# Normalisation moved from GpSimd to VectorE, and two PSUM banks each for queries and keys

### Which function is being tuned?

```python
def ffn(x):                                  # gate_w [8,1024], expert_w [8,1024,1024]
    logits = x @ gate_w.T
    w, sel = top_k(logits, 2); w = softmax(w, axis=1)
    w_full = zeros(n, 8).at[arange(n)[:, None], sel].add(w)
    expert_out = einsum('nc,edc->ned', x, expert_w)      # all 8 experts, dense
    return einsum('ne,ned->nd', w_full, expert_out)

def attn(x):                                 # 16 heads of 64
    q = exp(-(x @ Wq + bq)**2 / 2)
    k = exp(-(x @ Wk + bk)**2 / 2)
    v = x @ Wv + bv
    coeff = sum(q * k, axis=-1, keepdims=True)           # per head
    return (coeff * v) @ Wo + bo

x = x + 0.5 * ffn(layernorm(x))
x = x + attn(layernorm(x))
x = x + 0.5 * ffn(layernorm(x))
```

### What does the change do?

It has two parts. In `ln_chain` the last part is always on VectorE, whatever `use_gp` says. In the query and key loop the queries alternate between banks 0 and 2 and the keys between banks 1 and 3, the intermediate results alternate between the two halves of `yec`, and every wait for a buffer looks two steps back instead of one.

```diff
--- before.py
+++ after.py
@@ -290,19 +290,18 @@
         drain("se")
         bcv_done = inc("se", lambda s: s.copy(St.mrbb[:, :], B1[:, 0:T]), "se")
         drain("se")
-        wait("ve" if not use_gp else "gp", "se", bcv_done)
-        ap_eng, ap_sem = ("gp", "gq") if use_gp else ("ve", "ve")
+        wait("ve", "se", bcv_done)
         y_pair = {}
         for cp in range(NCH // 2):
             pp = cp % 2
             sv = sa[:, 2 * cp * T:(2 * cp + 2) * T].rearrange("p (h n) -> p h n", h=2)
             yv = yec[:, pp * 2 * T:(pp + 1) * 2 * T].rearrange("p (h n) -> p h n", h=2)
-            op(ap_eng, lambda E, _s=sv, _y=yv: E.tensor_sub(
+            op("ve", lambda v, _s=sv, _y=yv: v.tensor_sub(
                 _y, _s, St.mrbb[:, :].unsqueeze(1).to_broadcast([128, 2, T])))
-            drain(ap_eng)
-            y_pair[cp] = (ap_sem, inc(ap_eng, lambda E, _s=sv, _y=yv: E.tensor_mul(
-                _s, _y, St.rbb[:, :].unsqueeze(1).to_broadcast([128, 2, T])), ap_sem))
-            drain(ap_eng)
+            drain("ve")
+            y_pair[cp] = inc("ve", lambda v, _s=sv, _y=yv: v.tensor_mul(
+                _s, _y, St.rbb[:, :].unsqueeze(1).to_broadcast([128, 2, T])), "ve")
+            drain("ve")
             if cp % 2 == 1:
                 yield
         St.st["y_pair"] = y_pair
@@ -315,7 +314,7 @@
         logits_done = None
         for c in range(NCH):
             if c % 2 == 0:
-                wait_tok("pe", y_pair[c // 2])
+                wait("pe", "ve", y_pair[c // 2])
             fn = lambda tt, _c=c: tt.matmul(
                 B2[0:8, 0:T], Wg[:, _c * NE:(_c + 1) * NE],
                 sa[:, _c * T:(_c + 1) * T],
@@ -486,7 +485,7 @@
         for idx in range(min(NWB, 16)):
             load_for(idx)
 
-        wait_tok("pe", y_done)
+        wait("pe", "ve", y_done)
         qk_done = {}
         se_prev = {}
         se_q = {}
@@ -497,50 +496,58 @@
             wait_tok("pe", blk_loaded[(t, qb)])
             wait_tok("pe", blk_loaded[(t, kb)])
             for dj in (2 * j2, 2 * j2 + 1):
-                if dj >= 1:
-                    wait("pe", "se", q_read[dj - 1])
+                qbk = (B0, St.B[2])[dj % 2]
+                kbk = (B1, St.B[3])[dj % 2]
+                s2 = (dj % 2) * 4 * T
+                if dj >= 2:
+                    wait("pe", "se", q_read[dj - 2])
                 for c in range(NCH):
-                    fn = lambda tt, _c=c, _dj=dj, _i=pos[qb]: tt.matmul(
-                        B0[:, 0:T], lhs(_i, _c, _dj), sa[:, _c * T:(_c + 1) * T],
+                    fn = lambda tt, _c=c, _dj=dj, _i=pos[qb], _bk=qbk: tt.matmul(
+                        _bk[:, 0:T], lhs(_i, _c, _dj), sa[:, _c * T:(_c + 1) * T],
                         start=(_c == 0), stop=(_c == NCH - 1))
                     if c == NCH - 1:
                         qmm = inc("pe", fn, "pe")
                     else:
                         op("pe", fn)
-                if dj >= 1:
-                    wait("pe", "ve", k_read[dj - 1])
+                if dj >= 2:
+                    wait("pe", "ve", k_read[dj - 2])
                 for c in range(NCH):
-                    fn = lambda tt, _c=c, _dj=dj, _i=pos[kb]: tt.matmul(
-                        B1[:, 0:T], lhs(_i, _c, _dj), sa[:, _c * T:(_c + 1) * T],
+                    fn = lambda tt, _c=c, _dj=dj, _i=pos[kb], _bk=kbk: tt.matmul(
+                        _bk[:, 0:T], lhs(_i, _c, _dj), sa[:, _c * T:(_c + 1) * T],
                         start=(_c == 0), stop=(_c == NCH - 1))
                     if c == NCH - 1:
                         kmm = inc("pe", fn, "pe")
                     else:
                         op("pe", fn)
                 wait("se", "pe", qmm)
-                if dj >= 1:
-                    wait("se", "ve", qk_done[dj - 1])
-                q_read[dj] = inc("se", lambda s, _dj=dj: s.activation(
-                    yec[:, 0:T], B0[:, 0:T], ACT.Square,
+                if dj >= 2:
+                    wait("se", "ve", qk_done[dj - 2])
+                q_read[dj] = inc("se", lambda s, _dj=dj, _bk=qbk, _o=s2: s.activation(
+                    yec[:, _o:_o + T], _bk[:, 0:T], ACT.Square,
                     bias=Bias[:, 0 * 8 + _dj:0 * 8 + _dj + 1]), "se")
                 drain("se")
-                op("se", lambda s: s.activation(yec[:, T:2 * T], yec[:, 0:T], ACT.Exp, scale=-0.5))
+                op("se", lambda s, _o=s2: s.activation(
+                    yec[:, _o + T:_o + 2 * T], yec[:, _o:_o + T], ACT.Exp, scale=-0.5))
                 drain("se")
                 wait("ve", "pe", kmm)
-                if dj >= 1:
-                    wait("ve", "se", se_prev[dj - 1])
-                k_read[dj] = inc("ve", lambda v, _dj=dj: v.tensor_scalar(
-                    yec[:, 2 * T:3 * T], B1[:, 0:T], Bias[:, 1 * 8 + _dj:1 * 8 + _dj + 1], None, ALU.add), "ve")
+                if dj >= 2:
+                    wait("ve", "se", se_prev[dj - 2])
+                k_read[dj] = inc("ve", lambda v, _dj=dj, _bk=kbk, _o=s2: v.tensor_scalar(
+                    yec[:, _o + 2 * T:_o + 3 * T], _bk[:, 0:T],
+                    Bias[:, 1 * 8 + _dj:1 * 8 + _dj + 1], None, ALU.add), "ve")
                 drain("ve")
-                sq_done = inc("ve", lambda v: v.tensor_mul(
-                    yec[:, 2 * T:3 * T], yec[:, 2 * T:3 * T], yec[:, 2 * T:3 * T]), "ve")
+                sq_done = inc("ve", lambda v, _o=s2: v.tensor_mul(
+                    yec[:, _o + 2 * T:_o + 3 * T], yec[:, _o + 2 * T:_o + 3 * T],
+                    yec[:, _o + 2 * T:_o + 3 * T]), "ve")
                 wait("se", "ve", sq_done)
-                se_prev[dj] = inc("se", lambda s: s.activation(
-                    yec[:, 3 * T:4 * T], yec[:, 2 * T:3 * T], ACT.Exp, scale=-0.5), "se")
+                se_prev[dj] = inc("se", lambda s, _o=s2: s.activation(
+                    yec[:, _o + 3 * T:_o + 4 * T], yec[:, _o + 2 * T:_o + 3 * T],
+                    ACT.Exp, scale=-0.5), "se")
                 drain("se")
                 wait("ve", "se", se_prev[dj])
-                qk_done[dj] = inc("ve", lambda v, _dj=dj: v.tensor_mul(
-                    sc[:, _dj * T:(_dj + 1) * T], yec[:, T:2 * T], yec[:, 3 * T:4 * T]), "ve")
+                qk_done[dj] = inc("ve", lambda v, _dj=dj, _o=s2: v.tensor_mul(
+                    sc[:, _dj * T:(_dj + 1) * T], yec[:, _o + T:_o + 2 * T],
+                    yec[:, _o + 3 * T:_o + 4 * T]), "ve")
                 yield
             blk_free[qb] = C["pe"]
             blk_free[kb] = C["pe"]
```

### Where does the old version spend its time?

The page is one execution under the profiler, slowest core; times in us unless marked ns, Lnnn a source line. Parts: engine busy times, 40 slices in busy tenths (PEclk is TensorE's granted clock), DMA queues, the critical chain, the costliest instruction groups (busy, mean ns, idle before and its releaser), DMA issues.

```text
span 3154.5 us, 58020 instructions; the slowest of 8 cores (3147.0 to 3154.5 us)
## 1 busy us (share of the span) xinstructions
PE 2636.6 (84%) x22240; PEld 2079.9 (66%) x22240; DVE 842.8 (27%) x1792; ACT 526.3 (17%) x1201; POOL 1344.0 (43%) x1187
## 2 busy tenths in 40 slices
PE   0029869997899969998799978999699987999789
PEld 0018647785578747786577856787477865788568
DVE  0012432223321332224322143122422243222430
ACT  0011221102211121112211031111211112110310
POOL 1015235561455425552355514553255523555155
PEclk9999989999999989999899999999899999999999
DMA  9960220104101140103201041011401032010400
GB/s 145 185 164 1 93 95 28 55 1 131 57 28 54 41 134 15 71 12 108 81 28 55 1 148 41 28 55 54 134 11 72 1 108 81 28 41 1 161 28 28
DMA packets 48316, 205.21 MB, mean 65 GB/s; under 512 B 6040, under 2 KB 6040, under 8 KB 42928
## 3 DMA queue, kind: packets, MB, share of 16 engines
q1 hardware_dynamic: 43920, 176.20, 16.1%
q0 software_dynamic: 4128, 25.30, 5.2%
HBM read 201.61 MB, written 25.17 MB: 72 GB/s over the span
## 4 chain that ended last, share of the span: by engine, by line
PE 71%; DVE 8%; DMA 5%; POOLq 5%; issue 3%; ACT 3%; DVEq 1%; another core or an unknown queue 1%; POOL 1%; ACTq 0%; SPq 0%
PE P L435 54%; POOLq L118 5%; PE P L571 4%; PE P L503 3%; PE P L513 2%; DVE yecB L300 2%; DMA Wab<-w_attn 2%; PE P L611 2%; PE P L252 2%; PE P L224 1%; DMA Wexp<-w_exp 1%; DMA w_attn_bf<-Wab 1%; DVEq L118 1%; PE P L396 1%
## 5 line engine op out<-in xcount | busy, mean ns | idle before, releaser
L435 PE MATMUL P<-yecA,Wexp 128*128 128x256 bf16 x8192 | 934.8, 273 | 10.7 <-POOL yecA L425 8.9
L435 PE MATMUL P<-yecB,Wexp 128*128 128x256 bf16 x8192 | 921.1, 273 | 0.0
L435 PEld LDWEIGHTS P<-yecA,Wexp 128*128 128x128 bf16 x8192 | 784.8, 98 | 142.4 <-issue 51.4
L435 PEld LDWEIGHTS P<-yecB,Wexp 128*128 128x128 bf16 x8192 | 790.1, 98 | 118.1 <-issue 27.4
L425 POOL TENSOR_TENSOR yecA<-SAA,SCA 128x512 bf16<-128x512 bf16 x512 | 590.2, 1157 | 578.0 <-PE P L435 416.4
L425 POOL TENSOR_TENSOR yecB<-SAB,SCB 128x512 bf16<-128x512 bf16 x512 | 590.8, 1158 | 386.9 <-PE P L435 381.5
L453 DVE TENSOR_TENSOR XT<-XT,P 128x512 f32<-128x512 f32 x128 | 79.3, 682 | 652.1 <-PE P L435 652.1
L300 POOL TENSOR_TENSOR yecB<-SAB,mrbbB 128x512 bf16<-128x512 bf16 x32 | 36.8, 1151 | 399.8 <-ACT mrbbB L291 396.0
L224 PE MATMUL P<-SAA,onescol 128*1 128x256 bf16 x192 | 25.8, 278 | 207.0 <-DVE SAA L211 206.4
L224 PEld LDWEIGHTS P<-SAA,onescol 128*1 128x1 bf16 x192 | 14.5, 84 | 216.4 <-issue 212.6
L503 PE MATMUL P<-SAB,Wab 128*128 128x256 bf16 x512 | 77.5, 301 | 91.2 <-POOL SAB L303 73.1
(11 more groups left out here) (133 smaller groups left out, 2105.1 us busy)
## 6 DMA issues: line engine op xcount, KB each, us to landing
Wab<-w_attn_bf SPq DMA_DIRECT2D x256, 512.0 KB, 4.1
Wexp<-w_exp POOLq DMA_DIRECT2D x8, 2048.0 KB, 50.1
XT<-x_in SPq DMA_DIRECT2D x16, 1024.0 KB, 5.0
x_out<-XT SPq DMA_DIRECT2D x16, 1024.0 KB, 4.1
Wab<-w_attn POOLq DMA_DIRECT2D x16, 512.0 KB, 10.7
w_attn_bf<-Wab SPq DMA_DIRECT2D x16, 512.0 KB, 9.1
id<-c_id POOLq DMA_DIRECT2D x1, 32.0 KB, 2.7
IND<-c_ind POOLq DMA_DIRECT2D x1, 32.0 KB, 2.8
```

The lines of the kernel that those rows point to most:

```text
L435: fn = lambda tt, _e=e, _c=c, _dj=dj, _p=pp, _h=half, _bk=bank, _lo=lo: tt.matmul(_bk[:, _lo:_lo + T], Wexp[:, ((_e * NCH + _c) * D + _dj ...
```

### What were the times without the change?

| | before |
|---|---|
| time, two runs | 3159.07 and 3225.44 us, median 3192.26 us |
| the profiled execution's own time | 3156.08 us |
| its span on the slowest core | 3154.5 us (the cores: 3147.0 to 3154.5 us) |
| mean granted TensorE clock, by core | 0.968 to 0.972 |
| TensorE matmul busy | 2636.6 us, 84% of the span |
| GpSimd busy | 1344.0 us, 43% |
| VectorE busy | 842.8 us, 27% |
| ScalarE busy | 526.3 us, 17% |
| chain that ended last | TensorE 71%, VectorE 8%, DMA 5%, GpSimd's queue 5%, ScalarE 3% |

### What was predicted before the run?

TensorE sets the time, waiting for GpSimd's apply and for ScalarE to empty the query bank; 70 us (apply), 25 us (banks) and 16 us (clock) make 111 us off 3159 us, predicting 3045 us, range 2995 to 3105 us.

### Faster or slower?

Run time went down by 2.7%.

The kernel after took 3072.59 us (median of 11 runs) and the kernel before 3159.67 us (median of 10). The ratio is 0.9734, with a 95% interval of 0.971 to 0.9757. The medians, here and in the experiments, contain some runs in which one half of the chip was disturbed; the ratios leave those out, so that a ratio can differ from the quotient of the medians. The profiled execution of after took 3064.65 us, its span is 3062.9 us on the slowest core (the cores: 3053.1 to 3062.9 us), and the mean granted clock by core is 0.981 to 0.984. The span is 91.6 us shorter than that of before.

A forecast was written before the change was run, and what follows sets the result against it.

The forecast's parts named there:

- The direction: Whole kernel: faster, 3045 us against 3159 us; chance of faster by over 2% 0.86, of within 2% 0.12.
- the main term: Start of B's attention and A's gate: apply on VectorE saves 4.5 and 4.3 us a pair, 70 us over eight.
- VectorE was not slowed by GpSimd: Moved apply: GpSimd is otherwise idle there, so VectorE needs about 0.5 us a step, 4.0 us for eight.
- The feared loss: Running attention phase: VectorE's wait for the broadcast mean holds up evacuations, 128 us lost; chance of slower by over 2% 0.02.
- The strongest case for a slower kernel: 16 layer norm chains: TensorE stands still 8 us in each, 128 us lost against 70 saved, about 3215 us; chance 0.02.
- the term for the query and key loops: Query and key loops: two banks remove TensorE's 25.7 us of waits for ScalarE to empty the query bank, counted as 25 us.
- the limit behind it: Query and key loops: ScalarE's own work, the other stream's squares among it, is nearly as long as the matmuls.
- the 16 that were counted on: Clock after the pauses at B's attention start and A's gate: shorter pauses may give back 2 us a pair, 16 us.

### Why was the prediction right, and which term was too large?

**The direction and the main term were right.** The main cause of the measured time is that the last part of the layer norms beside attention, the apply, runs on VectorE instead of GpSimd. With that part alone moved, and one bank each for queries and keys as before, the kernel took 3076.32 us against 3154.13 us, a ratio of 0.9735 (0.9679 to 0.979); with the whole change the ratio is 0.9734 (0.971 to 0.9757). TensorE had nothing to do while that part ran: in the trace before, it waited 73.1 us for GpSimd at the eight starts of B's attention and 48.0 us at A's gate, and with the apply on VectorE 35.1 us at the former and 22.1 us at the latter. An operation of 128x512 bf16 takes 0.42 us on VectorE and 1.15 us on GpSimd. The prediction said 4.5 us a pair at the start and 4.3 us at the gate, 70 us together. The two stretches fell by 39.9 and 35.2 us over eight pairs, 75 us. TensorE's waits in them fell by 63.9 us; the rest is clock, as an estimate, since 149 of their matmuls began at the lower clock instead of 268, 13 us at 0.109 us each. VectorE had the time to spare there.

The Trainium skill, in "GPSIMD Engine Reference", section "Engine selection", prefers VectorE for an elementwise operation and calls GpSimd about two times slower with two inputs. The traces agree in direction; the ratio here is 1.15 to 0.42, or 2.7.

**As the prediction assumed, VectorE was not slowed by GpSimd.** Beside expert matmuls, for which GpSimd multiplies, the subtraction on VectorE took 1.20 us in the median of the kernel before; in the stretch with A's output, to which it was moved, GpSimd is idle now (in one pair busy for 9.20 us of an 18.3 us stretch before, for 0.00 of 13.8 us after) and it took 0.42 us. Section "Specifications" of the same page of the Trainium skill says that GpSimd shares its way to SBUF with VectorE operations that have two inputs there; the 0.42 and 1.20 us agree with it. In the trace before every subtraction on VectorE that overlapped a GpSimd operation took 0.85 to 1.42 us, while the multiplications took 0.42 us throughout.

**The feared loss did not come.** The strongest case for a slower kernel was that VectorE, working in order, would hold up the running attention phase by 8 us in each of 16 layer norms. The trace after shows little of it: the waits of the broadcast matmul behind VectorE's evacuations rose from 5.8 to 9.4 us over eight pairs, and the apply is one evacuation longer (4.4 us instead of 4.0). No stretch of the eight pairs grew, and all else behind the first expert matmul grew by 1.9 us.

**The step that failed is the term for the query and key loops.** The prediction took the 25.7 us for which TensorE waited on ScalarE's reading of the query bank as the gain of two banks, and gave as the limit behind it that ScalarE's own work is nearly as long as the matmuls. The loops fell by 15.9 us, not 25, and the reason was wrong. The trace before already had ScalarE busy for 13.9 us of a 25.4 us stretch in which TensorE was busy for 20.5 us. With the queries' exponential left out, 0.5 us less of ScalarE in each of 8 steps, the loops took 163.6 and 188.9 us against 164.4 and 189.8 us: ScalarE's load does not set their pace (on the average of the eight cores the two fell by 0.6 and 5.2 us); of the reason given the other stream's work on ScalarE shows up, as a wait for its squares. In all, 34.6 us of waits for the banks went away, more than the prediction counted, and the sum of waits fell by only 8.2 us. The other 7.7 us of the 15.9 lie in TensorE's busy time: it stopped 47 times in these loops instead of 95, and each stop lets the last matmul run for 0.27 us where the next would have started after 0.109 us, an estimate of 7.7 us. Some of it stays open, because on this core the clock worked the other way in these loops (213 matmuls at the lower level instead of 180, 3.6 us). The gain went into waits that had stood behind the old ones:

- In A's loop, to the weight blocks. The sum of TensorE's waits in it is 41.0 us before and 36.9 us after: 18.3 us of waits for the banks went away and the waits for weights rose from 4.8 to 18.2 us. Four buffers hold the weights of four steps, and the load into a buffer is asked for only when its block has been used. With the key weights' loads left out, A's loop fell to 149.3 us.
- In B's loop, to the steps of the other stream's layer norm that stand in TensorE's queue. Waits for the banks fell by 16.4 us, but those for the norm's cast rose from 5.6 to 8.5 us, for its squares from 2.8 to 7.1 us, for weights from 1.7 to 3.9 us, and for the last product of queries and keys from 14.3 to 17.1 us. With the norm put behind the loop, B's loop fell to 170.2 us, by 14 us of matmuls that left it and 5.6 us more, and the waits in it did not fall, 42.4 us against 36.6, because then the weights stopped it instead (23.9 us; 13.9 us on the average of the eight cores). So the weight blocks are the next limit in A's loop, and in B's they take the place of the norm's steps when these are gone.

**On the average of the cores the clock gave back some 10 us instead of the 16 that were counted on.** The pause at the start of B's attention fell from 8.9 to 4.4 us, and TensorE still began at the lower of its two levels: eight matmuls took 1.86 us, where eight at 2.4 GHz take 1.04 us (0.109 us from one start to the next and 0.27 us for the last). Over all eight of B's loops the granted clock was 0.906 before and 0.909 after, a loss of 18.6 and of 17.3 us. Of the matmuls that began at the lower clock, counted in the traces and averaged over the eight cores, there were 519 before and 432 after, an estimate of 9.5 us at 0.109 us each (on the slowest core 552 and 404, 16 us). This gain belongs to the apply: with the apply alone moved the average was 417, with the banks alone 539. Where it shows differs: in the kernel after the stretch with A's gate has 58 fewer and B's loop 5 fewer, with the apply alone the gate's has 5 more and B's loop 31 fewer.

**The sum.** Forecast were 70 for the apply, 25 for the banks and 16 for the clock, 111 us off 3159. The trace shows 75 in the two stretches of the apply (clock included), 16 in the loops and 6.7 us in A's values (clock in the main), less 1.9 us in all the rest and a start that was 4.3 us later, and the span fell by 91.6 us. The terms do not simply add up: alone, with GpSimd's waits left in place, the banks took the time to a ratio of 0.9909 (0.9876 to 0.9943), about 28 us, but on top of the apply they are worth less. By the times of the slowest core the apply alone and the whole change can't be told apart, 0.9735 and 0.9734. The mean span of the eight cores scatters less: in the runs that the ratios use it was 3066.5 to 3067.8 us with the apply alone (three runs) and 3056.3 to 3058.4 us with both (eight runs of nine, the ninth 3067.3 us), some 9 us in favour of the banks. These runs need not be from one chip, so that the 9 us stay an estimate, and why the banks give less there than alone stays open.

### What carries over to other kernels?

An operation on an idle engine is not free when the busiest engine waits for its end: what counts there is how long the chain is, and here moving eight operations from an engine that takes 1.15 us to one that takes 0.42 us was nearly the whole gain. A second buffer removes a wait only as far as the next one behind it, so before a row of waits is counted as a gain, look in the same loop for what TensorE would reach sooner, here the loads of the weights and the steps of another chain in its queue. A shorter pause also need not return the clock.

### What did the runs show of the hardware?

After a pause of 4.4 us TensorE began at half its clock just as after 8.9 us, 1.86 us for eight matmuls in both. A VectorE subtraction with two inputs in SBUF took 0.42 us with GpSimd idle and up to 1.42 us beside GpSimd's multiplications, more than the 1.15 us that GpSimd needs for the same size. One that began while such a multiplication ran ended about 0.28 us after it. The expert stretches of all 8 cores ran at a granted clock of 1.00, here 64 us without a dip in the kernel after:

```profile
941.50:1005.60 64.10, 62.69 (x552) 51.21 (x551) 14.54 (x28) 9.06 (x21) 36.81 (x32) 1.00 0.17 67
```
